# One-core decoder of four layers: the first layer's experts computed on rows sorted by expert

## The diff under test

Tokens are ranked within their expert by running sums of one-hot masks, each expert's rows are put at the next multiple of 128, and 16 indirect stores write the normed tokens into those rows of a device-memory buffer, which has been filled with zeros. Its 23 tiles of 128 rows (16 + 8 - 1, enough for any split of the tokens) belong to one expert each. Per tile, TensorE and VectorE load the expert's number from on-chip memory into a register and use it to address the weights and biases, all of which are held on the chip. The results go to a second buffer in device memory, and 16 indirect loads bring each token's row back, to be added to x with its probability. A tile's input and hidden values are transposed by TensorE, so the matmuls have tokens on the output's partitions. The bias stage is gone. The weights of the first matmul are loaded during the norm stage, the other weights and the biases during routing and the stores.

```diff
+                if ahead and ahead_in is not None:
+                    load_weights(sp, ahead, ahead_in)
...
+TILES = NT + E - 1
+ROWS = TILES * P
...
+                for pairs, sem in ahead:
+                    load_weights(sp, pairs, sem)
...
-                if top == 2:
+                if idx is not None:
...
+                def positions():
+                    dve.wait_ge(s["counted"], 1)
+                    dve.memset(before[:, 0, :], 0.0)
+                    dve.drain()
+                    for t in range(1, NT):
+                        dve.tensor_tensor(before[:, t, :], before[:, t - 1, :], cps[:, 1, (t - 1) * E:t * E], ALU.add)
+                        dve.drain()
...
                 choose(0)
                 if top == 1:
+                    dve.tensor_copy(cum[:], sel[:, 0])
+                    dve.drain()
+                    dve.sem_inc(s["chosen"], 1)
                     dve.wait_ge(s["exp"], 1)
                     dve.tensor_reduce(tot[:, 0, :, 0], p_[:], AX.X, ALU.add)
                     dve.drain()
-                    dve.reciprocal(tot[:, 0], tot[:, 0])
+                    dve.reciprocal(wsel[:], tot[:, 0])
+                    positions()
+                    dve.tensor_tensor(over[:], full[:].rearrange("p (e a) -> p e a", a=1).broadcast_to([P, E, NT]),
+                                      step[:, 0:NT].rearrange("p (a n) -> p a n", a=1).broadcast_to([P, E, NT]), ALU.is_gt)
...
+                    for e in range(1, E):
+                        dve.tensor_tensor(end[:, e:e + 1], end[:, e:e + 1], end[:, e - 1:e], ALU.add)
+                        dve.drain()
+                    dve.tensor_tensor(past[:], end[:].rearrange("p (a e) -> p a e", a=1).broadcast_to([P, TILES, E]),
+                                      step[:, NT:NT + TILES].rearrange("p (n a) -> p n a", a=1).broadcast_to([P, TILES, E]), ALU.is_le)
...
+                    dve.tensor_scalar(eid[:], owner[:], float(E - 1), None, ALU.min)
+                    dve.tensor_tensor(L[:], before[:], base[:].rearrange("p (a e) -> p a e", a=1).broadcast_to(flat), ALU.add)
...
+                    dve.tensor_copy(idx[:], at[:, :, 0:1])
...
-def add_expert_bias(c, name, wgt, b2):
+def sorted_experts(c, name, feat, idx, eid, wsel, first, second, biases, inner):
...
+                sp.wait_ge(c.sent, 16 * (c.rows_sent + NT))
+                for g in range(LOADS + 1):
+                    if g < LOADS:
+                        if g >= 2:
+                            sp.wait_ge(s["turned"], 4 * (g - 1))
+                        n, rows = four(c.rows_in, g)
+                        sp.dma_start(xr[:, g % 2, 0:n, :], rows).then_inc(s[f"x_in{g % 2}"], 16)
+                    if g >= 1:
+                        n, rows = four(c.rows_out, g - 1)
+                        sp.wait_ge(s["er"], 4 * (g - 1) + n)
+                        sp.dma_start(rows, er[:, (g - 1) % 2, 0:n, :]).then_inc(s[f"stored{(g - 1) % 2}"], 16)
+                for j in range(2):
+                    sp.wait_ge(s[f"stored{j}"], 16 * ((LOADS + 1 - j) // 2))
+            @block.gpsimd
+            def _(pool):
+                for t in range(NT):
+                    pool.indirect_dma_start(out=c.rows_in[:, :], out_offset=bass.IndirectOffsetOnAxis(ap=idx[:, t, 0:1], axis=0),
+                                            in_=feat[:, t, :], in_offset=None, bounds_check=ROWS - 1, oob_is_err=False).then_inc(c.sent, 16)
+                pool.wait_ge(c.sent, 16 * (c.rows_sent + NT))
+                for j in range(2):
+                    pool.wait_ge(s[f"stored{j}"], 16 * ((LOADS + 1 - j) // 2))
+                for t in range(NT):
+                    pool.indirect_dma_start(out=feat[:, t, :], out_offset=None, in_=c.rows_out[:, :],
+                                            in_offset=bass.IndirectOffsetOnAxis(ap=idx[:, t, 0:1], axis=0),
+                                            bounds_check=ROWS - 1, oob_is_err=False).then_inc(c.got[t // 4], 16)
             @block.tensor
             def _(pe):
+                def turn(i):
+                    g = i // 4
+                    if i % 4 == 0:
+                        pe.wait_ge(s[f"x_in{g % 2}"], 16 * (g // 2 + 1))
+                    if i >= 2:
+                        pe.wait_ge(s["xT"], i - 1)
+                    for k in range(KC):
+                        last = pe.transpose(tp[:, i % 2, k * P:(k + 1) * P], xr[:, g % 2, i % 4, k * P:(k + 1) * P], c.ident[:])
+                    last.then_inc(s["turned"], 1)
+                def up(i, e):
+                    pe.wait_ge(s["xT"], i + 1)
+                    if i == 0:
+                        pe.wait_ge(first_in, 16 * E)
+                    if i >= 2:
+                        pe.wait_ge(s["hb"], i - 1)
+                    for k in range(KC):
+                        last = pe.matmul(pu[:, i % 2, 0:inner], xT[:, i % 2, k, :], w1[:, bass.ds(e * (KC * inner) + k * inner, inner)],
+                                         start=(k == 0), stop=(k == KC - 1))
+                    last.then_inc(s["up"], 1)
+                def turn_hidden(i):
+                    pe.wait_ge(s["hb"], i + 1)
+                    if i >= 2:
+                        pe.wait_ge(s["hT"], i - 1)
+                    for m in range(MI):
+                        last = pe.transpose(th[:, i % 2, m * P:(m + 1) * P], hb[:, i % 2, m * P:(m + 1) * P], c.ident[:])
+                    last.then_inc(s["h_turned"], 1)
+                def down(i, e):
+                    pe.wait_ge(s["hT"], i + 1)
+                    if i == 0:
+                        pe.wait_ge(second_in, 16 * E)
+                    if i >= 2:
+                        pe.wait_ge(s["er"], i - 1)
+                    for m in range(MI):
+                        last = pe.matmul(po[:, i % 2, 0:D], hT[:, i % 2, m, :], w2[:, bass.ds(e * (MI * D) + m * D, D)],
+                                         start=(m == 0), stop=(m == MI - 1))
+                    last.then_inc(s["down"], 1)
+                for i in range(TILES + 3):
+                    if i < TILES:
+                        turn(i)
+                    if 1 <= i <= TILES:
+                        up(i - 1, pe.value_load(eid[0:1, i - 1:i], min_val=0, max_val=E - 1))
+                    if 2 <= i <= TILES + 1:
+                        turn_hidden(i - 2)
+                    if i >= 3:
+                        down(i - 3, pe.value_load(eid[0:1, i - 3:i - 2], min_val=0, max_val=E - 1))
             @block.scalar
             def _(act):
+                for i in range(TILES + 2):
+                    if i < TILES:
+                        act.wait_ge(s["turned"], i + 1)
+                        if i >= 2:
+                            act.wait_ge(s["up"], i - 1)
+                        act.activation(xT[:, i % 2].rearrange("p k n -> p (k n)"), tp[:, i % 2, 0:D], ACT.Copy).then_inc(s["xT"], 1)
+                    if i >= 2:
+                        act.wait_ge(s["h_turned"], i - 1)
+                        if i >= 4:
+                            act.wait_ge(s["down"], i - 3)
+                        act.activation(hT[:, i % 2].rearrange("p m n -> p (m n)"), th[:, i % 2, 0:inner], ACT.Relu).then_inc(s["hT"], 1)
             @block.vector
             def _(dve):
+                dve.wait_ge(bias_in, 32)
+                for i in range(TILES + 2):
+                    if i < TILES:
+                        e = dve.value_load(eid[0:1, i:i + 1], min_val=0, max_val=E - 1)
+                        dve.wait_ge(s["up"], i + 1)
+                        if i >= 2:
+                            dve.wait_ge(s["h_turned"], i - 1)
+                        dve.tensor_tensor(hb[:, i % 2, :], pu[:, i % 2, 0:inner], b1[:, bass.ds(e * inner, inner)], ALU.add).then_inc(s["hb"], 1)
+                    if i >= 2:
+                        q = i - 2
+                        g = q // 4
+                        e = dve.value_load(eid[0:1, q:q + 1], min_val=0, max_val=E - 1)
+                        dve.wait_ge(s["down"], q + 1)
+                        if q % 4 == 0 and g >= 2:
+                            dve.wait_ge(s[f"stored{g % 2}"], 16 * (g // 2))
+                        dve.tensor_tensor(er[:, g % 2, q % 4, :], po[:, q % 2, 0:D], b2[:, bass.ds(e * D, D)], ALU.add).then_inc(s["er"], 1)
                 for t in range(NT):
+                    if t % 4 == 0:
+                        dve.wait_ge(c.got[t // 4], 16 * (c.rows_got + 4))
+                    x_t = c.x[:, t, :]
+                    dve.scalar_tensor_tensor(out=x_t, in0=feat[:, t, :], scalar=wsel[:, t, 0:1], in1=x_t, op0=ALU.mult, op1=ALU.add)
...
 def l0_ffn(c):
     nc, d = c.nc, c.dram
-    norm_transpose(c, "l0f_ln", c.x, dst_T=c.xT)
-    with nc.sbuf_tensor("l0f_wgt", [P, NT, E], F32) as wgt:
-        route(c, "l0f_r", c.xT, d["l0f_Wr"], wgt, bias=d["l0f_br"])
-        experts(c, "l0f_e", c.xT, wgt, E, 512, d["l0f_W1"], d["l0f_W2"], b1=d["l0f_b1"])
-        add_expert_bias(c, "l0f_b", wgt, d["l0f_b2"])
+    inner = d["l0f_W1"].shape[2]
```

(125 more changed lines are left out.)

23 lines of the change are left out of this document (8 added, 15 removed).

## The program it belongs to

```python
tokens = x.reshape(-1, d)                                   # 2048 x 256, after a layer norm
probs = jax.nn.softmax(tokens @ Wr + br, axis=-1)           # 8 experts
expert = jnp.argmax(probs, axis=-1)
max_prob = jnp.take_along_axis(probs, expert[:, None], axis=-1)
h = jax.nn.relu(jnp.einsum('td,edh->teh', tokens, W1) + b1[None])     # 256 -> 512
y = jnp.einsum('teh,ehd->ted', h, W2) + b2[None]                      # 512 -> 256
out = jnp.take_along_axis(y, expert[:, None, None], axis=1)[:, 0, :]
x = x + (out * max_prob).reshape(x.shape)
```

## Baseline

| what | before |
|---|---|
| median of 3 runs (lowest to highest) | 7011.06 us (7004.82 to 7014.75) |
| profiled execution: its own time, its span | 6999.82 us, 6998.1 us |
| TensorE, VectorE, ScalarE, GpSimd busy | 79%, 52%, 31%, 14% of the span |
| mean granted TensorE clock | 0.92 of full speed |
| norm stage of the first layer's feed-forward part begins | 1375 us |
| four transposes (128x128, float32) in that norm stage | 0.60 us |
| first and last addition of an expert's output to x | 1435.7 us and 1861.0 us |
| weights from device memory, 8 experts | 16 transfers of 512 KB, 4.3 us each to land |

### Profiler output for the unedited kernel

The page is one execution under the profiler, slowest core; times in us unless marked ns, Lnnn a source line. Parts: engine busy times, 40 slices in busy tenths (PEclk is TensorE's granted clock), DMA queues, the critical chain, the costliest instruction groups (busy, mean ns, idle before and its releaser), DMA issues. The chain is left out here.

```text
span 6998.1 us, 74660 instructions
## 1 busy us (share of the span) xinstructions
PE 5539.3 (79%) x25520; PEld 3295.7 (47%) x25630; DVE 3640.7 (52%) x5886; ACT 2193.4 (31%) x3174; POOL 981.9 (14%) x737
## 2 busy tenths in 40 slices
PE   6777777799978448767977877787878787787999
PEld 3333332256545323324656666666665233334665
DVE  5665658811234674975546555555554555553112
ACT  3444458711162131003222222222211544441111
POOL 2010100000000112425311111111111001122001
PEclk8999999999999779989989999999989999998999
DMA  0000000000000000000000000000000000001220
GB/s 34 7 7 3 3 6 1 0 24 18 24 5 7 10 28 17 0 11 33 0 7 5 5 5 5 5 5 5 1 15 13 4 4 4 2 8 66 86 92 22
DMA packets 72577, 104.26 MB, mean 15 GB/s; under 512 B 13542, under 2 KB 56122, under 8 KB 71544
## 3 DMA queue, kind: packets, MB, share of 16 engines
q1 hardware_dynamic: 69240, 96.68, 4.1%
q0 software_dynamic: 3072, 4.25, 0.2%
HBM read 93.51 MB, written 11.53 MB: 15 GB/s over the span
## 5 line engine op out<-in xcount | busy, mean ns | idle before, releaser
L672 DVE TENSOR_REDUCE l3x_s_negmax<-l3x_s_ps 128x1 f32<-128x1024 f32 x256 | 304.3, 1221 | 129.8 <-PE l3x_s_ps L477 129.7
L1080 PE MATMUL l0x_rho<-l0x_z,l0x_sel 128*77 128x512 f32 x616 | 302.4, 615 | 76.1 <-DVE l0x_z L1044 68.6
L672 DVE TENSOR_REDUCE l0a_negmax<-l0a_ps 128x1 f32<-128x1024 f32 x256 | 304.3, 1220 | 91.6 <-PE l0a_ps L477 87.7
L1015 ACT ACTIVATE l0x_h<-l0x_feT,l0x_txb 128x1024 f32 x308 | 329.2, 1138 | 22.5 <-DVE l0x_z L1044 22.4
L642 ACT ACTIVATE l3x_s_pt<-l3x_s_ps 128x1024 f32<-128x1024 f32 x256 | 247.2, 1023 | 129.8 <-PE l3x_s_ps L537 129.4
L2703 PE MATMUL l3a_p_ps<-l3a_wsb,xT 128*128 128x512 f32 x512 | 241.1, 635 | 48.1 <-issue 39.9
L477 PE MATMUL l0a_ps<-l0a_part,l0a_qm 128*128 128x512 bf16 x472 | 161.7, 420 | 134.2 <-DVE l0a_negmax L672 79.3
L1398 DVE SCALAR_TENSOR_TENSOR x_res<-l0f_e_ps,l0f_wgt,x_res 128x256 f32<-128x256 f32 x128 | 61.9, 484 | 388.7 <-PE l0f_e_ps L1358 388.7
L477 PE MATMUL l3x_s_ps<-l3x_s_part,l3x_s_qm 128*128 128x512 bf16 x480 | 160.5, 414 | 121.8 <-DVE l3x_s_negmax L672 69.0
L1346 PE MATMUL l0f_e_ps<-xT,l0f_e_w 128*128 128x512 f32 x512 | 226.5, 597 | 10.5 <-DMA l0f_e_b<-in_l0f_b 10.5
L2914 POOL TENSOR_TENSOR l3a_i_Lm<-l3a_i_LT,l3a_masks 128x512 f32<-128x512 f32 x96 | 124.8, 1300 | 729.2 <-PE l3a_i_ps L2836 374.0
(11 more groups left out here) (867 smaller groups left out, 12231.7 us busy)
## 6 DMA issues: line engine op xcount, KB each, us to landing
l0f_e_w<-in_l0f_W SPq DMA_DIRECT2D x16, 512.0 KB, 4.3
l3f_w<-in_l3f_g SPq DMA_DIRECT2D x8, 1024.0 KB, 4.9
l3f_w<-in_l3f_u SPq DMA_DIRECT2D x8, 1024.0 KB, 7.0
l3f_w<-in_l3f_d SPq DMA_DIRECT2D x8, 1024.0 KB, 5.7
l3a_wsb<-in_l3a_w SPq DMA_DIRECT2D x9, 512.0 KB, 3.5
l0a_w<-in_l0a_wqk SPq DMA_DIRECT2D x8, 512.0 KB, 3.4
x_res<-in_x SPq DMA_DIRECT2D x1, 2048.0 KB, 8.2
l1a_qkw_cs<-in_l1a_cs SPq DMA_DIRECT2D x2, 1024.0 KB, 7.6
```

The lines of the kernel that those rows point to most:

```text
L672: dve.tensor_reduce(negmax[:, m // HC, m % HC, :], ps[:, bank:bank + 2, :], AX.XY, ALU.max, negate=True).then_inc(s["mx_done"], 1)
L1015: last = act.activation(h[:, t % 2, k, :], feT[:, k, bass.ds(bi * S, S)], ACT.Tanh, bias=txb[:, k, bass.ds(bi * S2 + t, 1)])
L1080: last = pe.matmul(rho[0:S2, hf, :], sel[:, S2 - 1 - t:2 * S2 - 1 - t], z[:, t % 2, hf * 512:(hf + 1) * 512], start=(t == 0), stop=(t == S ...
```

## Expected

TensorE was taken to bound the replaced stage: 468 us go, and 12 + 31 + 105 + 31 = 179 us come instead, saving 289 us. That gave 6722 us, with a range of 6685 to 6780 us.

## Timing with the edit

Faster: a run takes 4.1% less time than it did.

The kernel takes 6722.55 us (median of 4 runs, 6718.87 to 6724.73) where the kernel before takes 7007.94 us (4 runs, 6990.97 to 7014.75): a ratio of 0.9594, 95% interval 0.9581 to 0.9607, so 285 us less. The profiled execution took 6722.84 us, with a span of 6721.1 us.

What follows compares the result with a forecast made beforehand.

Steps and rivals of the forecast that it cites:

- What bounds the replaced stage: First layer's expert stage: TensorE bounds it, busy for 436.84 of 437.00 us at a granted clock of 1.00.
- 468 us stretch: From the wait for weights before the first layer's experts through the bias stage, about 1411 to 1879 us: all goes.
- Routing plus 12 us: First layer's routing also counts and ranks: 3.5 us of running sums and some twenty small operations, put at 12 us.
- The tile term, 4.3 us a tile: Loop of 23 tiles: 2.7 us of matmuls and transposes, plus register reads and lower clock; 4.3 us each, 99 us.
- Fill and empty, 6 us: Ends of the tile loop: 6 us to fill and empty the pipeline, added to the tiles' 99 us.
- 105 us: The whole tile loop: 99 us for 23 tiles and 6 us to fill and empty the pipeline.
- Indirect transfers, 31 us each way: Before and after the tiles: sixteen indirect stores, then sixteen loads, 21 us of issue each; 31 us with landing and the rest.
- The sum, 289 us: Whole change: 468 us go and 179 us come instead, so 289 us saved.
- the 179 us that the prediction put in: New serial work in the first layer: routing 12, stores 31, tile loop 105, last store and loads 31 us.
- Slower by register loads of many microseconds: Tile loop: register loads stall TensorE and VectorE, clock stays at half; over 17 us a tile, about 7030 us; slower 0.02.

## Looking back

### Why the prediction was right, and where it was right by luck

**What bounds the replaced stage: right.** The prediction said that TensorE does, with its matmuls filling 436.84 of 437.00 us of the expert stage, in a 468 us stretch that goes entirely. Before, the part from its norm to the second layer took 504.9 us, and 216.3 us after. The main cause of the 285 us by which the kernel got faster is the smaller amount of TensorE work: 1,536 matmul instructions for eight experts over all tokens became 276, plus 138 transpositions, and TensorE's time in the expert stage fell from 437 to 101 us. With eight more tiles through the same loop the kernel took 6759.03 us instead of 6722.55, 4.6 us a tile, so the time goes with the number of tiles. Per 128 tokens and expert the new form is dearer, 4.10 us against 437 / 128 = 3.41 us, because of the transpositions; it wins because 23 such tiles run, not 128.

**Routing plus 12 us: right.** It became 12.8 us longer from the norm's start. About 10 us are the running sums and small vector operations; the rest is a later, slower start of the routing's matmuls. In a second profile of both kernels it was 10.3 us longer (35.3 to 45.6).

**The tile term, 4.3 us a tile: right in size, wrong in make-up.** This is the step that failed. It put two matmuls of 0.44 us and four of 0.22 us per tile with transpositions at 2.7 us, and gave 1.6 us to register loads and a lower clock. The 0.44 and 0.22 us were busy time divided by the *instruction* count, but were multiplied by the number of *calls* in the source; each float32 matmul call is two instructions. Before, the stage's 8 x 4 x 4 x 2 = 256 calls of 512 columns stood as 512 instructions in the trace, so the factor could be read ahead, and so could the price: 3.41 us per 128 tokens and expert, and six transpositions. Right is 4 x 0.43 + 8 x 0.216 us and 0.65 us of transpositions: 4.10 us at a granted clock of 1.00. The Trainium skill ("FP8 and Floating Point Precision", TensorE Precision Notes) says that true float32 takes four passes through the array. An estimate by that rule at 2.4 GHz, 4 x 512 / 2400 = 0.85 us per 512-column call, agrees with the 1.71 us that two such calls take here.

Register loads were not the missing 1.6 us: with the loads taken out and experts fixed in the program a tile stayed at 4.11 us. With the second matmul done twice it grew by 1.73 us, the full length of the added matmuls. The lower clock, the other half of the 1.6 us, cost about 3.5 us in the whole tile stretch, 0.15 us a tile. The loads appear in the trace ahead of their use, 0.3 us each (by tile, after the change; q marks the sequencer):

```profile
L1759 PEldq TENSOR_LOAD <-l0f_eid x23: 297/301/499, 1450.8 to 1547.7; - x23
L1763 PEldq TENSOR_LOAD <-l0f_eid x23: 295/301/420, 1458.8 to 1555.9; - x23
```

The Trainium skill ("DMA: Bandwidth & Descriptors", Latency and other measured facts) puts the floor of a `tensor_load` at about 600 ns. The 0.30 us measured here is half of it, and the measurement decides.

**Fill and empty, 6 us: too small.** The tile stretch was 109.4 us, of which 23 x 4.10 = 94.3 us are tiles. The other 15.1 us are four waits for reloaded rows (6.3 us), register loads that can't run ahead after such a wait (2.3 us), one first matmul at half speed after a wait (1.7 us), and, for the rest of about 5 us, the very first matmul at half speed with the ends of the pipeline. The waits come from the order of SyncE's queue: the request for the next four tiles' rows stands behind the store of four earlier tiles, which waits for the last of their outputs, and the rows take 4.7 us to land. The buffer isn't what holds it back: for the wait that ended at 1499.74 us it had been free for 20 us when the request was issued, at 1494.82 us. That another order would end the waits is argued from this; no run changed the order. The prediction did not see these waits. Its 105 us came close because a tile was put 0.2 us too long (23 x 0.2 = 4.6 us).

**Indirect transfers, 31 us each way: right, 3 us too high each.** They took 27.7 and 28.5 us at about 1.3 us an issue, as in the fourth layer. Four plain transfers each way of the same bytes, unsorted, in place of the 16 indirect ones made it 12.6 and 13.5 us, so about 15 us each way is the price of issuing them one by one, with TensorE idle. The weights were hidden: the last of their transfers was issued at 1415.8 us, none took more than 14.6 us to land, and the first transposition came at 1450.8 us.

**The sum, 289 us: 288.6 us in the part, 285 us in the medians.** The closeness is partly luck. The two profiles' spans differ by 277.0 us only, mostly because the second layer up to its feed-forward norm took 14.8 us more in the one after, where the cross-attention ran at a granted clock of 0.60. A second profile of the same kernel had 1.00 there; that stretch was 9.4 us shorter, and the kernel took 6710.56 us instead of 6722.84. Why the clock differs is open. Within the 179 us that the prediction put in, the errors cancel too: a make-up of the tile that was wrong, fill and empty too small, transfers 6 us too large.

**Slower by register loads of many microseconds:** it would have needed over 17 us a tile; with 4.10 us there was no sign of it. The 7030 us given for it was also mis-added: 390 us of tiles with the other terms (12 + 31 + 6 + 31) are 470 us against the 468 that go, about 7013 us.

### What to carry to other kernels

When a price per instruction is taken from a trace, count instructions on the other side too: divide the trace's count by the calls in the source before multiplying by calls. Where a loop keeps one engine busy without a gap, a register load per iteration for choosing weights is free, but a wait for data exposes it again. Much of what a sparse form gives back has no matmul beside it: of the 178 us put in here, about 30 were the issue of 32 indirect transfers and a further 26 the rest of the way through device memory. And look at what stands ahead of a request for data in its queue: here the buffer was free for 20 us while the request stood behind a store that waited for results. Putting the request first is the edit to try; no run here shows what it gives.

### What the runs showed of the hardware

A register load from on-chip memory took 0.30 us in the sequencer and was hidden behind queued matmuls; after a wait the first matmul came 0.85 us behind the transposition with the load and 0.27 us without it. A gap of 1.8 us on TensorE was sometimes followed by matmuls at about half speed (3.54 us for four instructions instead of 1.88, after the gap that ended at 1499.74 us) and sometimes not (1.98 us after the similar gap that ended at 1480.62 us), in one and the same execution. The granted clock was 0.52 under the first and 1.00 under the second. The same kernel ran one cross-attention at a granted clock of 0.60 in one execution and 1.00 in another; the stretch that holds it took 554.6 and 545.2 us.
